# First layer's FFN: the gate applied to each expert's down product in a PSUM group of its own, not to the expert's input

## The chip, the cores and the metric

One Trainium2 chip (trn2), 8 cores. Every core runs the same program on two batch items of its own (16 batch items in all), with no exchange between cores. The metric is the device time in microseconds of the slowest core, as the median over runs. In this text TensorE is PE, VectorE is DVE, ScalarE is ACT, GpSimd is POOL, as in the rows.

## What is computed

A stack of six parts over x (16 x 256 x 128, float32), each on a layernorm of x and added to x: FFN 0, attention 0, FFN 0 again, FFN 1, attention 1, FFN 1 again. The change is in FFN 0, which is a mixture of 8 experts and a shared one:

```
logits = flat @ router_w.T
probs = softmax(logits);  topk_p, topk_i = top_k(probs, 2)
combine[t, topk_i] = topk_p / max(sum(topk_p), 1e-9)
out = sum over e of  (square(relu(flat @ w_fc[e].T)) @ w_proj[e].T) * combine[:, e]
out = out + square(relu(flat @ shared_fc.T)) @ shared_proj.T
x = x + 0.5 * out
```

All 8 experts are computed for every token; combine is zero for the six that are not chosen. w_fc[e] is 512 x 128, w_proj[e] 128 x 512.

## The kernel before

The program is a fixed list of instructions for each engine, with semaphores between them. PHASES is F0, A0, F0, F1, A1, F1, and each phase handles the core's two batch items one after the other, so there are four F0 items: (0,0), (0,1), (2,0), (2,1). They are called items 0 to 3 below. An item is 256 tokens (N = 256).

**An F0 item** is 18 units (NU0) of two chunks of 128 hidden values. Units 0 and 1 are the shared expert; then come four pairs of experts (PAIRS), 4 units a pair. Every float32 product is made of three matmuls on values split in a high and a low part (three(), L1257 to L1261: hi by hi, hi by lo, lo by hi). So a unit is 6 matmuls up, and 6 down. The steps of a unit c:

- PE: up (L1333), into one of three PSUM banks.
- ACT: r_f = relu (L728), h_f = square (L736).
- POOL: hhi, the high part (L606).
- DVE: hlo = h_f - hhi (lo_of, L1082 to L1085), an operation with two SBUF inputs.
- PE: down (L1351), five units later (LAG = 5), all 18 units of an item into one accumulator acc_of(it) in bank 3.

**The gate** goes in ahead of the experts. Since relu squared is homogeneous of degree two, relu(g x)^2 = g^2 relu(x)^2, the kernel multiplies the expert's input by the square root of its gate. gate0 (L963 to L1016) is 17 small steps on DVE; the square root is one operation of POOL between its steps 10 and 15 (sqrt_of, L579). Then for each pair q: gated_x (L585 to L595) makes xe on POOL from xn and the gate, four operations 128x128; turn_xe (L1291) transposes them on PE, four transposes; ACT makes xehi (L718), DVE xelo (L1078); the pair's ups read these. TURN_XE = {0: 0, 3: 1, 6: 2, 10: 3} gives the unit after which pair q is turned. The first pair of an item is made by POOL in the last units of the item before (it == 0), or at the item's start. Only units 0 and 1 read the ungated xthi and xtlo.

**The end of an item:** ACT copies the accumulator out (acc_out, L687), PE transposes it (turn_acc, L1318), DVE adds it to x (x_add, L954). In the item that follows these steps stand at the units ACC_OUT = 4, TURN_ACC = 5, X_ADD = 5; the next item's layernorm, transposes, router and gates follow at the units XN, TURN_XN, XT_HI, ROUTE, GATE_DVE.

**Weights** come in pieces of 768 columns into four staging buffers (DMAs of SP's queue, L523); of each piece POOL makes the high part (pieces_hi, L559 to L572; for every second piece of FFN 1's weights ACT does, BY_ACT), DVE the low part (piece_lo, L914). In item 0 it is FFN 0's weights (12 pieces), in item 1 attention 0's (4), in items 2 and 3 FFN 1's (11). A stage is given back when the low part is made (w_lo).

**F1** works in 17 units. Its gates are spread over tokens by a matmul with a selection matrix (cb, L1448 to L1465, in the banks GATES = (4, 5, 7)) and multiplied by DVE onto the hidden values (L1133).

The order on each engine is written out by hand: each engine's f0_item() walks the units, and prepare() hangs the side work on unit numbers. Each engine works its list strictly in order, so whatever waits holds up everything behind it.

## Time and profile before

| | |
|---|---|
| median of 3 runs | 424.36 us (423.67 to 425.22) |
| the profiled execution, its own time | 424.17 us |
| its span on the slowest core (core 7) | 422.2 us |
| spans of the 8 cores | 417.9 to 422.2 us |
| busy: PE, DVE, ACT, POOL | 362.4, 298.8, 284.0, 235.9 us |
| mean granted clock, core 7 | 0.974 |

The span runs from the first to the last instruction of the profiled core; the execution's own time holds 2.0 us more. Busy time is the time with at least one instruction of the engine under way. A mean over the whole program says little here, as the six phases have different limits: F0 runs from about 9 to 95 us and from about 154 to 232 us, attention 0 between them, F1 from 229 to 300 and from 353 us on. The rows of the section on the trace are therefore given by stretch.

### The profile page before, as it was taken

The page shows a single profiled execution, that of the slowest core. Times are in us where ns is not written, and L with a number is a line of the kernel's source. Part 1 is how long each engine was busy: PE and PEld are TensorE (multiplying, and loading weights), DVE is VectorE, ACT ScalarE, POOL GpSimd, SP SyncE. Part 2 cuts the span into 40 slices and gives each one's busy share as a digit, 9 for nine tenths or more (in the row PEclk, how much of TensorE's full clock was granted, in tenths as well). Part 3 has the DMA queues.
Part 4 walks back from the last instruction along what each step waited for, and adds up shares of the span by engine and source line. Part 5 has one row for each costly group of instructions (what it writes and reads, how often), then busy time and mean ns, then how long its engine had stood idle before and what let it go on. Part 6 is the DMA issues. An engine that isn't in the chain of part 4 may idle for free.

```text
span 422.2 us, 8610 instructions; the slowest of 8 cores (417.9 to 422.2 us)
## 1 busy us (share of the span) xinstructions
PE 362.4 (86%) x2868; PEld 318.9 (76%) x2868; DVE 298.8 (71%) x882; ACT 284.0 (67%) x671; POOL 235.9 (56%) x351
## 2 busy tenths in 40 slices
PE   1386879999999978896997998999989989898996
PEld 1286868997776757795997987989756657797995
DVE  3678967947646573897699688674768876868753
ACT  1366567758878455883888666766778967676773
POOL 3899799924434346969873064235557751134053
PEclk9999999999999999997898999899969999999999
DMA  7626402100000000222110100000000000000000
GB/s 190 149 87 187 131 2 74 47 31 2 2 2 4 0 2 3 74 77 68 45 57 1 28 1 2 2 0 2 2 2 0 3 2 2 1 2 0 14 2 13
DMA packets 7853, 13.80 MB, mean 33 GB/s; under 512 B 1313, under 2 KB 4130, under 8 KB 7810
## 3 DMA queue, kind: packets, MB, share of 16 engines
q1 hardware_dynamic: 7810, 13.26, 11.4%
q8 instruction: 23, 0.38, 0.3%
q14 instruction: 20, 0.16, 0.1%
HBM read 12.99 MB, written 0.26 MB: 31 GB/s over the span
## 4 chain that ended last, share of the span: by engine, by line
PE 42%; POOL 20%; DVE 19%; issue 12%; ACT 4%; DMA 1%; SPq 0%; DVEq 0%; POOLq 0%; ACTq 0%
PE bank L1259 9%; PE bank L1260 8%; PE bank L1261 8%; POOL xe L593 7%; POOL hhi L606 7%; PE bank L1594 4%; DVE hlo L1085 3%; DVE h_f L1133 3%; PE bank L1617 3%; PE bank L1465 2%; POOL w0hi L572 2%; PE bank L1583 2%; DVE xn L942 2%; PE bank L1560 2%; DVE masked L1162 2%
## 5 line engine op out<-in xcount | busy, mean ns | idle before, releaser
L728 ACT ACTIVATE r_f<-bank 128x512 f32<-128x512 f32 (+1 forms) x140 | 82.2, 587 | 29.6 <-PE bank L1261 28.0
L1085 DVE TENSOR_TENSOR hlo<-h_f,hhi 128x512 fp32r<-128x512 f32 (+1 forms) x108 | 84.3, 794 | 13.0 <-POOL hhi L606 10.9
L666 POOL TENSOR_SCALAR probs<-probs,rsums 128x128 f32<-128x128 f32 (+1 forms) x128 | 51.1, 412 | 44.1 <-DVE rsums L1176 43.8
L609 POOL TENSOR_TENSOR hlo<-h_f,hhi 128x512 fp32r<-128x512 f32 x32 | 42.1, 1320 | 50.4 <-ACT hhi L744 50.4
L1133 DVE TENSOR_TENSOR h_f<-bank,r_f 128x512 f32<-128x512 f32 x64 | 43.9, 689 | 34.8 <-PE bank L1465 31.8
L826 ACT ACTIVATE probs<-masked,negmax 128x128 f32<-128x128 f32 (+1 forms) x128 | 53.5, 421 | 19.1 <-DVE negmax L1162 18.6
L744 ACT ACTIVATE hhi<-h_f 128x512 fp32r<-128x512 f32 (+1 forms) x68 | 42.0, 618 | 34.8 <-DVE h_f L1133 33.9
L606 POOL TENSOR_SCALAR hhi<-h_f 128x512 fp32r<-128x512 f32 x72 | 54.4, 762 | 14.6 <-ACT h_f L736 14.4
L1162 DVE CUSTOM_DVE_ANT_0 masked<-bank,consts 128x128 f32<-128x128 f32 (+1 forms) x128 | 36.0, 319 | 34.6 <-PE bank L1585 34.1
L736 ACT ACTIVATE h_f<-r_f 128x512 f32<-128x512 f32 x72 | 45.4, 632 | 5.5 <-DVE hlo L1085 3.9
L593 POOL TENSOR_SCALAR xe<-xn,gate 128x128 f32<-128x128 f32 x64 | 45.1, 715 | 2.1 <-DVE gate L1015 2.1
L1259 PE MATMUL bank<-xehi,w0hi 128*128 128x256 f32 x128 | 38.8, 303 | 7.8 <-DVE xelo L1078 5.3
L1259 PE MATMUL bank<-hhi,w0hi 128*128 128x256 f32 x144 | 43.0, 299 | 0.6 <-ACT acc_sb L693 0.6
L1259 PE MATMUL bank<-hhi,w1hi 128*128 128x256 f32 x132 | 42.1, 319 | 0.8 <-ACT acc_sb L693 0.8
L1260 PE MATMUL bank<-hlo,w0hi 128*128 128x256 f32 x144 | 41.2, 286 | 0.0
L1259 PE MATMUL bank<-xthi,w1hi 128*128 128x256 f32 x132 | 39.3, 298 | 2.1 <-DVE w1lo L917 2.1
L1261 PE MATMUL bank<-hhi,w0lo 128*128 128x256 f32 x144 | 41.1, 286 | 0.0
L1260 PE MATMUL bank<-xtlo,w1hi 128*128 128x256 f32 x132 | 38.0, 288 | 0.0
L1261 PE MATMUL bank<-xthi,w1lo 128*128 128x256 f32 x132 | 37.8, 286 | 0.0
L577 POOL TENSOR_TENSOR rstd<-var,nhalf 128x2 f32<-128x2 f32 x12 | 9.5, 792 | 50.5 <-DVE var L937 50.5
L1260 PE MATMUL bank<-hlo,w1hi 128*128 128x256 f32 x132 | 36.8, 279 | 0.0
L1261 PE MATMUL bank<-hhi,w1lo 128*128 128x256 f32 x132 | 36.8, 279 | 0.0
(162 smaller groups left out, 1072.2 us busy)
## 6 DMA issues: line engine op xcount, KB each, us to landing
stage<-in_w SPq DMA_DIRECT2D x23, 384.0 KB, 3.2
stage<-in_wqkv SPq DMA_DIRECT2D x4, 384.0 KB, 3.7
wout<-in_wout SPq DMA_DIRECT2D x1, 512.0 KB, 5.1
sel<-in_sel SPq DMA_DIRECT2D x1, 384.0 KB, 6.3
...
```

The source lines that it names most:

```text
L593: ins = nc.gpsimd.tensor_scalar(xe[:, q % 2, e, j, :], xn[:, it, j, :], gate[:, it, j, 2 * q + e:2 * q + e + 1], 1.0, ALU.mult, ALU.mult)
L606: nc.gpsimd.tensor_scalar(hi, h, 1.0, 1.0, ALU.mult, ALU.mult).then_inc(hi_made.by(g), 1)
L666: ins = nc.gpsimd.tensor_scalar(p, p, rsums[:, u % PR, t:t + 1], 1.0, ALU.mult, ALU.mult)
L728: nc.scalar.activation(r_f[:, g % RR, 0:n], bank[g % UPB][:, 0:n], func).then_inc(act_made.by(g), 1)
L736: nc.scalar.activation(h_f[:, g % HR, :], r_f[:, g % RR, :], ACT.Square).then_inc(h_made.by(g), 1)
L826: ins = nc.scalar.activation(dst, src, ACT.Exp, bias=negmax[:, u % PR, t:t + 1], scale=-1.0, accum_out=sums[:, u % PR, t:t + 1])
L1085: nc.vector.tensor_tensor(hlo[:, g % RING, 0:n], h_f[:, g % HR, 0:n], hhi[:, g % RING, 0:n].bitcast(F32), ALU.subtract).then_inc(lo_made.b ...
L1133: ins = nc.vector.tensor_tensor(h, bank[gate_bank(ph, it, c)][:], r, ALU.mult)
L1162: ins = nc.vector.tensor_tensor_reduce(out=MASKEDS[a.kind][:, u % MASKED_BUFS, cols], in0=bank[u % 2][:, cols], in1=mask[:, cols], scale=- ...
L1259: nc.tensor.matmul(o, whi, vhi, start=start, stop=False)
L1260: nc.tensor.matmul(o, whi, vlo, start=False, stop=False)
L1261: return nc.tensor.matmul(o, wlo, vhi, start=False, stop=stop)
```

## The change

The experts' ups now all read the ungated xthi and xtlo. The downs of two units (one expert, or the shared one) form a PSUM group of their own, in bank 3 or 4 in turn (GROUPS = 9 groups an item). DVE takes each group out: the shared one by a plain copy into acc_sb, each expert's by a multiplication with its gate (gated_of). POOL adds it to acc_sb in SBUF (sum_of_group). The gates reach the layout of the products (tokens along the free axis, the same value in all 128 partitions) as in F1: split in three bfloat16 parts (3 more steps of gate0 in place of the square root: 20 instead of 17), transposed (turn_cw), copied by ACT (cwt_of), spread by two matmuls for each pair with a selection matrix into bank 5 (spread), and copied to SBUF by DVE (spread_copy, 128x512). xe, xehi, xelo, sqrt_of, turn_xe and F0's acc_out are gone.

The side work of an item that follows an F0 item moves one unit later (BEHIND_F0, since()). In item 0 the gates' steps move from ahead of the first unit into units 0 to 4 (START_GATES), and five of FFN 0's weight pieces (0, 2, 5, 8, 11) go to ACT for their high part. The attention's tail issues a third up of item 2 (A_UPS). The x_add after item 1 moves from step 0 to step 1 of attention 0, the transpose from step 5 to 6. F1's first item after F0 uses only banks 5 and 7 for its first four units. SP loads ident_b and the new sel0 ahead of weight piece 4.

```
+BEHIND_F0 = 1
+START_GATES = {0: (1, 2, 3, 4), 1: (5, 6, 7, 8, 9), 2: (10, 11, 12, 13), 3: (14, 15, 16, 17), 4: (18, 19, 20)}
+TURN_GATES = {"F0": 0, "F1": 0, "A": 1, "start": 5}
+GATED = {2 * k + LAG + 2: k for k in range(GROUPS)}
+SPREAD = {4 * q + LAG + 2: q for q in range(PAIRS)}
+SPREAD_COPY = {4 * q + LAG + 3: q for q in range(PAIRS)}
-A_UPS = {"A0": (18, 20), "A1": (18, 20, 21)}
+A_UPS = {"A0": (18, 20, 21), "A1": (18, 20, 21)}
-GATE_SQRT = {("F0", "F0"): 13, ("A0", "F0"): 20}
...
-        BY_ACT = [i for i in range(*P1) if (i - P1[0]) % 2 == 0]
+        BY_ACT = [i for i in range(*P0) if i in (0, 2, 5, 8, 11)] + [i for i in range(*P1) if (i - P1[0]) % 2 == 0]
...
+            def sum_of_group(ph, it, k):
+
+                pool.wait_ge(gated_done.sem, gated_done.at(ph, it, k + 1))
+                if k > 1:
+                    pool.wait_ge(acc_summed.sem, acc_summed.at(ph, it, k - 1))
+                nc.gpsimd.tensor_tensor(acc_sb[:, it, :], acc_sb[:, it, :], gated[:, k % 2, :],
+                                        ALU.add).then_inc(acc_summed.sem, 1)
...
+                elif k == 16:
+                    ins = nc.vector.tensor_copy(g_parts[:, :, 0, :], gate[:])
...
+            def gated_of(ph, it, k):
+
+                dve.wait_ge(down_done.sem, down_done.at(ph, it, 2 * k + 2))
+                b = bank[group_bank(ph, it, k)]
+                if k == 0:
...
+                    nc.vector.tensor_copy(acc_sb[:, it, :], b[:, 0:N]).then_inc(gated_done.sem, 1)
+                    return
+                e = (k - 1) % 2
+                dve.wait_ge(spread_copied.sem, spread_copied.at(ph, it, (k - 1) // 2 + 1))
...
+                nc.vector.tensor_tensor(gated[:, k % 2, :], b[:, 0:N], gs[:, (k - 1) // 2 % 2, N * e:N * e + N],
+                                        ALU.mult).then_inc(gated_done.sem, 1)
+
+            def spread_copy(ph, it, q):
+
+                dve.wait_ge(spread_done.sem, spread_done.at(ph, it, q + 1))
+                nc.vector.tensor_copy(gs[:, q % 2, :], bank[SPREAD_BANK][:]).then_inc(spread_copied.sem, 1)
...
+            def spread(ph, it, q):
+
+                if q == 0:
+                    pe.wait_ge(cwt_ready.sem, cwt_ready.at(ph, it, 1))
+                if q or it:
+                    pe.wait_ge(spread_copied.sem, spread_copied.at(ph, it, q))
+                elif ph:
+                    pe.wait_ge(x_added.sem, x_added.at(ph - 1, 1, 1))
                 for e in range(2):
+                    mm = nc.tensor.matmul(bank[SPREAD_BANK][:, N * e:N * e + N], sel0[:, 2 * q + e, :], gt0[:, it, :],
+                                          start=True, stop=True)
+                mm.then_inc(spread_done.sem, 1)
...
+            def down_of_group(ph, it, c):
+                k, s = c // 2, slot(ph, it, c)
+                if c % 2 == 0:
...
+                    elif gated_done.past(ph, it, k - 1):
+                        pe.wait_ge(gated_done.sem, gated_done.at(ph, it, k - 1))
...
-                    if c < SHU:
-                        if ph == 0 or it:
-                            up_of_tokens(ph, it, c)
-                    else:
-                        q, n = divmod(c - SHU, PAIR_UNITS)
-                        if n == 0:
-                            pe.wait_ge(xe_lo.sem, xe_lo.at(ph, it, q + 1))
-                        e = n // (PAIR_UNITS // 2)
-                        up(ph, it, c, w0hi, w0lo, [(xehi[:, q % 2, e, :], xelo[:, q % 2, e, :])] * 2)
+                    if ph == 0 or it or c >= len(A_UPS["A0"]):
+                        up_of_tokens(ph, it, c)
```

How the orders of the engines move, at three places.

DVE, start of item 0, before: from the last steps of the gates (g_m, gate) over the low parts of weight pieces 2 and 3 (L917), xelo of the first pair, to the low part of unit 3.

```order
L1011 TENSOR_TENSOR g_m<-g_m,g_sq 128x16
L1013 TENSOR_TENSOR g_m<-g_m,g_sq 128x16
L1015 TENSOR_TENSOR gate<-g_m 128x16
L917 TENSOR_TENSOR w0lo<-stage,w0hi 128x768 x2
L1078 TENSOR_TENSOR xelo<-bank,xehi 128x512
L1085 TENSOR_TENSOR hlo<-h_f,hhi 128x512
L917 TENSOR_TENSOR w0lo<-stage,w0hi 128x768
L1085 TENSOR_TENSOR hlo<-h_f,hhi 128x512
L917 TENSOR_TENSOR w0lo<-stage,w0hi 128x768
L1085 TENSOR_TENSOR hlo<-h_f,hhi 128x512
```

The same place now: behind xtlo come the low parts of four pieces, and only then the gates (L1002 is their first step).

```order
L940 TENSOR_TENSOR w0lo<-stage,w0hi 128x768 x4
L1002 TENSOR_REDUCE g_l<-bank 128x16
L1004 TENSOR_REDUCE g_s<-g_l 128x2
L1006 TENSOR_TENSOR g_e<-g_l,g_s 128x16
L1008 TENSOR_REDUCE g_s<-g_x 128x2
L1010 RECIPROCAL g_s<-g_s 128x2
L1012 TENSOR_TENSOR g_p<-g_x,g_s 128x16
L1015 MAX g_mx<-g_p 128x8 x2
L1017 TENSOR_TENSOR g_s<-g_mx 128x2
L1019 TENSOR_SCALAR g_s<-g_s 128x2
L1021 RECIPROCAL g_s<-g_s 128x2
L1133 TENSOR_TENSOR hlo<-h_f,hhi 128x512
```

The pieces stand ahead of the gates, no xelo stands ahead of the first hlo, and the first hlo follows step 9 of the gates instead of the whole of them and the first pair.

POOL, start of item 2, behind attention 0, before: the square root, then xe and hhi in turn.

```order
L582 TENSOR_TENSOR g_sq<-g_w,phalf 128x4
L593 TENSOR_SCALAR xe<-xn,gate 128x128 x6
L606 TENSOR_SCALAR hhi<-h_f 128x512
L593 TENSOR_SCALAR xe<-xn,gate 128x128 x2
L606 TENSOR_SCALAR hhi<-h_f 128x512
L593 TENSOR_SCALAR xe<-xn,gate 128x128 x2
L606 TENSOR_SCALAR hhi<-h_f 128x512
L593 TENSOR_SCALAR xe<-xn,gate 128x128 x2
L606 TENSOR_SCALAR hhi<-h_f 128x512 x3
```

The same place now; the first row is the last of attention 0's.

```order
L700 TENSOR_SCALAR probs_106<-probs_106,rsums 128x192
L647 TENSOR_SCALAR hhi<-h_f 128x512 x6
L623 TENSOR_SCALAR w1hi<-stage 128x768
L628 TENSOR_TENSOR rstd<-var,nhalf 128x2
L647 TENSOR_SCALAR hhi<-h_f 128x512 x3
L635 TENSOR_TENSOR acc_sb<-acc_sb,gated 128x256
L647 TENSOR_SCALAR hhi<-h_f 128x512 x2
L635 TENSOR_TENSOR acc_sb<-acc_sb,gated 128x256
```

The six xe ahead of the first hhi and the square root are gone; the first sum of a group stands behind the ninth hhi.

DVE, in item 1, between the statistics of the next item's layernorm and its xtlo, before:

```order
L1085 TENSOR_TENSOR hlo<-h_f,hhi 128x512
L917 TENSOR_TENSOR wqkv_lo<-stage,wqkv_hi 128x768
L1085 TENSOR_TENSOR hlo<-h_f,hhi 128x512
L942 TENSOR_SCALAR xn<-x,mv,rstd 128x128 x2
L1078 TENSOR_TENSOR xelo<-bank,xehi 128x512
L1085 TENSOR_TENSOR hlo<-h_f,hhi 128x512 x2
L917 TENSOR_TENSOR wqkv_lo<-stage,wqkv_hi 128x768
L948 TENSOR_TENSOR xtlo<-bank,xthi 128x256
```

The same place now, with the shared group's copy (acc_sb), a pair's spread gates (gs) and a group's product (gated):

```order
L1133 TENSOR_TENSOR hlo<-h_f,hhi 128x512
L1108 COPY acc_sb<-bank 128x256
L1133 TENSOR_TENSOR hlo<-h_f,hhi 128x512
L1123 COPY gs<-bank 128x512
L965 TENSOR_SCALAR xn<-x,mv,rstd 128x128 x2
L1133 TENSOR_TENSOR hlo<-h_f,hhi 128x512
L940 TENSOR_TENSOR wqkv_lo<-stage,wqkv_hi 128x768
L1117 TENSOR_TENSOR gated<-bank,gs 128x256
L1133 TENSOR_TENSOR hlo<-h_f,hhi 128x512
```

One xelo gives way to a copy of 256, a copy of 512 and, further on, a product of 256 for every second unit; none of the three has two SBUF inputs.

## Rows read from the trace of the kernel before

**Rows 1.** The page, part 4: the chain that ended last, by engine.
```profile
PE 42%; POOL 20%; DVE 19%; issue 12%; ACT 4%; DMA 1%; SPq 0%; DVEq 0%; POOLq 0%; ACTq 0%
```

**Rows 2.** Windows, core 7: length; busy (count) of PE, PEld, DVE, ACT, POOL; clock; DMA.
```profile
9.10:59.50 50.40, 33.99 (x238) 31.86 (x239) 39.92 (x88) 26.02 (x47) 44.95 (x53) 1.00 0.46 125
59.50:89.50 30.00, 28.70 (x235) 27.47 (x234) 24.22 (x35) 23.27 (x41) 27.49 (x35) 1.00 0.18 54
89.50:95.80 6.30, 6.30 (x51) 5.53 (x50) 0.03 (x1) 3.16 (x6) 0.00 (x0) 1.00 0.00 0
153.60:165.00 11.40, 9.17 (x79) 7.96 (x78) 5.03 (x25) 4.85 (x11) 4.43 (x10) 1.00 0.00 1
165.00:197.40 32.40, 26.33 (x210) 25.21 (x209) 26.77 (x57) 24.48 (x44) 28.18 (x37) 0.98 0.20 62
197.40:232.00 34.60, 31.10 (x234) 30.13 (x234) 29.26 (x58) 27.48 (x47) 23.80 (x33) 0.89 0.13 41
232.00:265.90 33.90, 30.85 (x250) 29.30 (x250) 25.60 (x56) 21.93 (x38) 12.67 (x12) 0.95 0.04 9
```

**Rows 3.** Waits of VectorE, 9.1 to 59.5 us: waiting <- releaser: total, times, longest.
```profile
DVE w0lo L917 <- POOL w0hi L572: 3.1, 3, 1.7
DVE xelo L1078 <- ACT xehi L718: 3.0, 1, 3.0
DVE hlo L1085 <- POOL hhi L606: 2.2, 3, 1.1
```

**Rows 4.** Waits of VectorE, 59.5 to 89.5 us.
```profile
DVE wqkv_lo L917 <- POOL wqkv_hi L572: 2.7, 2, 1.9
DVE hlo L1085 <- POOL hhi L606: 2.1, 4, 0.9
```

**Rows 5.** Waits of VectorE, 165.0 to 197.4 us.
```profile
DVE hlo L1085 <- POOL hhi L606: 4.7, 6, 1.1
```

**Rows 6.** Waits of VectorE, 197.4 to 232.0 us.
```profile
DVE hlo L1085 <- POOL hhi L606: 1.9, 3, 0.9
```

**Rows 7.** Single lines: count, duration ns min/median/max, first and last start, forms.
```profile
L593 POOL TENSOR_SCALAR xe<-xn,gate x64: 362/372/1790, 16.1 to 213.0; 128x128 f32<-128x128 f32 x64
...
L606 POOL TENSOR_SCALAR hhi<-h_f x72: 610/618/1322, 19.6 to 228.1; 128x512 fp32r<-128x512 f32 x72
...
L572 POOL TENSOR_SCALAR w0hi<-stage x12: 826/1266/1617, 7.6 to 45.2; 128x768 fp32r<-128x768 f32 x12
...
L1085 DVE TENSOR_TENSOR hlo<-h_f,hhi x108: 408/686/1452, 21.4 to 415.7; 128x512 fp32r<-128x512 f32 x104, 128x256 fp32r<-128x256 f32 x4
...
L1078 DVE TENSOR_TENSOR xelo<-bank,xehi x16: 674/678/692, 20.7 to 219.5; 128x512 fp32r<-128x512 f32 x16
...
L1008 DVE TENSOR_TENSOR g_m<-consts,g_if x4: 174/176/177, 15.1 to 188.3; 128x16 f32<-128x16 f32 x4
```

**Rows 8.** Windows of L1085 (hlo) and of L917 (w0lo) alone, 9.1 to 59.5 us.
```profile
9.10:59.50 50.40, 15.72 (x18) 1.00 0.46 125
...
9.10:59.50 50.40, 12.93 (x12) 1.00 0.46 125
```

**Rows 9.** The page, part 5: xe on POOL: count, busy, mean ns, idle before.
```profile
L593 POOL TENSOR_SCALAR xe<-xn,gate 128x128 f32<-128x128 f32 x64 | 45.1, 715 | 2.1 <-DVE gate L1015 2.1
```

**Rows 10.** Single lines, as rows 7: two nearest operations of the added kinds.
```profile
L609 POOL TENSOR_TENSOR hlo<-h_f,hhi x32: 1260/1297/1876, 245.0 to 414.9; 128x512 fp32r<-128x512 f32 x32
...
L1191 DVE TENSOR_TENSOR x<-bank,x x4: 403/415/423, 145.9 to 361.4; 128x256 f32<-128x256 f32 x4
```

**Rows 11.** Two short windows, all engines.
```profile
200.00:205.00 5.00, 5.00 (x34) 5.00 (x34) 3.30 (x5) 3.69 (x7) 4.99 (x8) 0.73 0.20 63
215.00:230.00 15.00, 12.36 (x104) 11.86 (x103) 14.65 (x32) 13.70 (x23) 7.91 (x10) 1.00 0.05 15
```

**Rows 12.** Timeline of VectorE at the start of item 2: start, us, what, idle before.
```profile
162.06 0.42 DVE L1191 TENSOR_TENSOR x<-bank,x 128x256 f32<-128x256 f32 x1 [4.16 <-PE bank L1560]
...
164.35 0.69 DVE L1085 TENSOR_TENSOR hlo<-h_f,hhi 128x512 fp32r<-128x512 f32 x1 [0.53 <-POOL hhi L606]
```

More of the change, by code:

```diff
@@ L221, with turn_gates_at, since, gated_group @@
 PT_ACT = {"A0": ((), (13, 14, 15)), "A1": ((2, 5, 8, 11, 14), (2, 5, 8, 11, 13, 14, 15))}
+def turn_gates_at(ph, it):
+    prv = preceding(ph, it)
+    return TURN_GATES["start" if prv is None else PHASES[ph] if is_ffn(prv) else "A"]
 def route_kind(ph, nxt):
     return (PHASES[ph], PHASES[nxt[0]]) if is_ffn(nxt) else None
+def since(ph, it, c):
+    prv = preceding(ph, it)
+    return c - BEHIND_F0 if is_ffn(prv) and PHASES[prv[0]] == "F0" else c
+def gated_group(ph, it, c):
+    if PHASES[ph] == "F0" and c in GATED:
+        return ph, it, GATED[c]
+    prv = preceding(ph, it)
+    if is_ffn(prv) and PHASES[prv[0]] == "F0" and c + NU0 in GATED:
+        return *prv, GATED[c + NU0]
+    return None
+def pair_spread(ph, it, c):
+    if PHASES[ph] == "F0" and c in SPREAD_COPY:
+        return ph, it, SPREAD_COPY[c]
+    prv = preceding(ph, it)
+    if is_ffn(prv) and PHASES[prv[0]] == "F0" and c + NU0 in SPREAD_COPY:
+        return *prv, SPREAD_COPY[c + NU0]
+    return None
 def late(u, lag, ph, it):
@@ L381, in build @@
         GATES = (4, 5, 7)
+        SPREAD_BANK = 5
+        gate_banks, before_in = {}, {}
+        for q, kind in enumerate(PHASES):
+            if kind == "F1":
+                last = {}
+                for i in range(BATCHES):
+                    for c in range(1, NU1):
+                        b = (5, 7)[c % 2] if PHASES[q - 1] == "F0" and i == 0 and c <= 4 else GATES[(c + 1 + 16 * i) % 3]
+                        gate_banks[q, i, c] = b
+                        before_in[q, i, c] = last.get(b)
+                        last[b] = q, i, c
         def acc_of(it):
@@ L636, in ffn_item @@
                     parts_of_unit(ph, it, c)
+                if PHASES[ph] == "F0" and not is_ffn(nxt):
+                    for k in (6, 7, 8):
+                        sum_of_group(ph, it, k)
             def attention_item(ph, it):
@@ L763, in tail @@
                     if not a.early:
-                        for n, (name, i) in enumerate(a.prelude):
-                            if n == LAG:
-                                acc_out(ph, it)
+                        for name, i in a.prelude:
                             job_act(nxt[0], a, 0, name, i)
@@ L1092, in prepare @@
                     y_of(prv[0], ATTENTION[PHASES[prv[0]]], 1)
+                pair = pair_spread(ph, it, c)
+                if pair:
+                    spread_copy(*pair)
+                group = gated_group(ph, it, c)
+                if group:
+                    gated_of(*group)
+                if (ph, it) == (0, 0):
+                    for k in START_GATES.get(c, ()):
+                        gate0(0, 0, k)
+                c = since(ph, it, c)
                 if c == X_ADD and is_ffn(prv):
@@ L1119, in f0_item @@
                 lo_of(ph, it, NU0 - 1)
+                if not is_ffn(following(ph, it)):
+                    for k in (6, 7, 8):
+                        if k == 7:
+                            spread_copy(ph, it, 3)
+                        gated_of(ph, it, k)
                 tail(ph, it)
@@ new lines, in spread_at, with turn_cw @@
+            def spread_at(ph, it, c):
+                if PHASES[ph] == "F0" and c in SPREAD:
+                    spread(ph, it, SPREAD[c])
+                prv = preceding(ph, it)
+                if is_ffn(prv) and PHASES[prv[0]] == "F0" and c + NU0 in SPREAD:
+                    spread(*prv, SPREAD[c + NU0])
+            def turn_cw(ph, it):
+                pe.wait_ge(gate_dve.sem, gate_dve.at(ph, it, gate_dve.per[PHASES[ph]]))
+                if (ph, it) == (0, 0):
+                    pe.wait_ge(dma_sel0, 32)
+                if PHASES[ph] == "F0":
+                    turned = bank[MISC][0:3 * E0, 0:P].bitcast(BF16)
+                    for j in range(BT):
+                        mm = nc.tensor.transpose(turned[:, j * P:(j + 1) * P], g_parts[:, j, :, :].rearrange("p k e -> p (k e)"),
+                                                 ident_b[:])
+                    mm.then_inc(cw_turned.sem, 1)
+                    return
@@ L1733 @@
     sel[:, 16, :] = np.eye(P)
+    for e in range(E0):
+        for part in range(3):
+            sel[part * E0 + e, 17 + e, :] = 1
     import ml_dtypes
-    sel = sel.reshape(P, 17 * P).astype(ml_dtypes.bfloat16)
+    sel = sel.reshape(P, (17 + E0) * P).astype(ml_dtypes.bfloat16)
     arrays = {
```

255 lines of the change are left out of this document (117 added, 138 removed), and 4 rows, old and new, of the table GATE_DVE.

## Prediction

> Difference that a measurement of this kernel can tell: about 0.3%, 1.3 us.
>
> **What bounds it now.** The chain of waits comes first [rows 1]: PE holds 42% of it, POOL and DVE 20% and 19%. POOL's share is the thing to see, since it is busy only 56% of the span. The windows say where [rows 2]. I cut the four F0 items by the end of DVE's last hlo of each: A 9.1 to 59.5 (item 0), B 59.5 to 89.5 (item 1), E 165.0 to 197.4 (item 2), F 197.4 to 232.0 (item 3). They are 147.4 us together. POOL is busy 44.95 of 50.4, 27.49 of 30.0, 28.18 of 32.4 and 23.80 of 34.6 us there; DVE 39.9, 24.2, 26.8 and 29.3, so 120.2 us, and idle 27.2. PE takes 235 matmuls in 30.0 us in B, 0.122 us each at 96% busy, so an item's 216 matmuls alone would take 26.4 us: PE is near its limit in B, not in the others.
>
> The waits of DVE name POOL: 3.1 us for the weights' high parts and 2.2 for hhi in A, 2.7 and 2.1 in B, 4.7 in E, 1.9 in F [rows 3 to 6]. The single lines [rows 7] show more than waiting. xe takes 0.37 us at the median and up to 1.79, hhi 0.62 up to 1.32, hlo 0.69 up to 1.45, while xelo, which reads one operand from PSUM, is 0.67 to 0.69 always. So POOL's operations and DVE's with two SBUF inputs stretch one another. In A, 18 hlo took 15.7 us where 18 x 0.686 is 12.3, and 12 weight low parts 12.9 [rows 8] where some 11.4 would do: 0.95 each, estimated from hlo's 0.686 at 512 columns and 0.408 at 256.
>
> So F0 is bound by POOL and DVE working in turn (hhi, hlo, weight pieces, xe), with gaps for the gates at the start of items.
>
> **The change, part by part.**
>
> *POOL.* It loses 21, 12, 15 and 12 xe in A, B, E and F (0.372 us each undisturbed [rows 7], 0.715 as they run [rows 9], so 15.0, 8.6, 10.7 and 8.6 us), the square roots, and in A four weight pieces of 1.27 (the fifth lies before 9.1 us). It gains 5, 8, 5 and 8 sums 128x256 with two SBUF inputs. The nearest row is POOL's two-input operation of 512 at 1.30 us [rows 10]; I take half, 0.65, between 0.37 (an xe, 128 wide) and 1.30. POOL's busy share then goes from 0.89 to about 0.5 in A, 0.92 to 0.82 in B, 0.87 to 0.6 in E, and stays near 0.6 in F.
>
> *DVE.* It loses 5, 4, 3 and 4 xelo of 0.68. It gains for an item: one copy of 256, eight products of 256 at 0.415 (a row of the same shape, PSUM with SBUF [rows 10]), and four copies of 512 from PSUM, which I price as xelo, 0.68, between 0.415 and 0.69. Six of an item's nine groups and three copies fall inside its own stretch: 0.41 + 5 x 0.415 + 3 x 0.68 = 4.5 us; the other 1.9 go to the next one. Five more small gate instructions an item at 0.176 [rows 7] are 0.9, twice in A, once in E. With POOL less busy the stretching shrinks: 4.9 us too much in A for hlo and weights, of which I take off 1.8 to 2.1; 0.3 in B, 0.8 in E, none in F. New busy time: A 39.9 - 3.4 + 4.5 + 1.8 - 2.1 = 40.7; B 24.2 - 2.7 + 1.9 + 4.5 - 0.3 = 27.6; E 26.8 - 2.0 + 4.5 + 0.9 - 0.8 = 29.4; F 29.3 - 2.7 + 1.9 + 4.5 = 33.0. Together 130.7, so 10.5 us more than now.
>
> *DVE's idle time.* This decides. Of A's 10.5 us, 3.0 was the wait for the first xehi [rows 3]; it goes. Of the waits for POOL I take away two thirds in A and E, where POOL's share falls by a third or more (3.5 and 3.1), and one third in B and F (1.6 and 0.6). In F another 1.7 goes: in 200 to 205 us DVE is busy 3.30 of 5.00 while PE, fully busy, gets 34 matmuls through at a granted clock of 0.73 [rows 11], a mix of 1.2 and 2.4 GHz that followed PE's wait for item 3's first xe; no up waits for a gate now. Left: A 4.0, B 4.2, E 2.5, F 3.0. That DVE can run so full is seen in 215 to 230, 14.65 of 15.0 [rows 11]. Stretches: 44.7, 31.8, 31.9, 36.0, together 144.4, so **-3.0 us**.
>
> *Start of item 2.* The first hlo stands at 164.35, behind xelo. Now it stands behind DVE's add of attention 0's last product, whose wait for PE ends at 162.06, done 162.48 [rows 12]. The gates are ready before that and ACT's square of unit 0 no longer stands behind xehi, but ACT's cwt and PE's turn_cw do wait behind PE's last attention products. 164.35 - 162.48 = 1.9, taken as **-2.0** with the third up already made.
>
> *End of item 1.* DVE is idle from 89.5 to 95.8 while PE is full [rows 2], so products 6 to 8 hide there. Behind the last down stand a product and a sum (0.42 + 0.65) ahead of the turned transpose, which has moved a step later: **+0.2**. If PE's prelude were shorter, 1.1.
>
> *Start of F1.* Three products and a copy, 1.9 us, now stand among F1's first units, where DVE is busy 25.6 of 33.9 and PE 30.9 [rows 2]. A third of it: **+0.6**; bounds 0 and 1.9. The pair of gate banks and the unit's delay of the side work (BEHIND_F0) I cost at nothing: their cover is PE's 91% there; without it a unit, 2 us.
>
> *PE, ACT, SP.* PE loses 16 transposes and gains 8 spread and 2 gate matmuls an item, less than a microsecond either way at 0.12. ACT loses four xehi and acc_out, gains one small copy, and in A five pieces; it is busy 26.0 of 50.4. SP issues two small DMAs ahead of weight piece 4, whose stage is free only after the first low part, so they are covered.
>
> Sum: -3.0 - 2.0 + 0.2 + 0.6 = -4.2 us, against the profiled execution's own 424.17 (span 422.2, 0.2 below the median): **420.0 us**.
>
> **Bounds.** The sum at 0.37 or 1.30 for 26 POOL sums moves POOL by -7 or +17 us; the lower end makes up 3 us at most, the upper brings POOL back to 0.9 in B and with it case 3. All idle left at 5 us in place of 13.7 gives 411. Own range of the forecast: 415.5 to 424.
>
> **Rivals.**
>
> 1. *The turn-taking stays the bound and DVE's new work is free*, as none of it has two SBUF inputs. Then the stretches change by what leaves the turn: A -21 x 0.372 - 4 x 0.83 + 5 x 0.65 = -7.8, B -12 x 0.372 + 8 x 0.65 = +0.7, E -15 x 0.372 + 5 x 0.65 = -2.3, F +0.7: -8.7, with the other terms -9.9, **414.3**. For it: POOL's 27.5 of 30.0 in B. Against: DVE would need 130.7 of 138.7 us, 94%. The Trainium skill (SBUF — State Buffer, section SBUF: two separate sides) states this as an exclusive lock of a port pair, held for the whole instruction, for a DVE operation with two SBUF inputs against POOL. The trace agrees that such operations stretch and xelo does not, but not with the whole instruction: in B 18 x (0.686 + 0.618) + 12 x 0.372 + 4 x 0.83 = 31.3 us of them, without the low parts, fitted in 30.0.
>
> 2. *The early ups are held.* PE meets the gates' transpose at unit 5 of item 0, and DVE makes the gates only between four pieces and the hlo of units 0 to 3. If PE stands there as long as it stood for xe, A gains 3 less and item 2 nothing: 420.0 + 3 + 2.0 = **425.0**, no change.
>
> 3. *DVE becomes the bound with its gaps as they are (slower).* DVE works in order; hlo still waits for hhi, and products wait for spread gates. If only xehi's 3.0 us goes and the stretching stays, the stretches are 130.7 + 3.2 + 24.2 = 158.1, +10.7, with the other terms +9.5: **433.7**. It decides from 17.9 us of idle on (147.4 + 1.2 - 130.7); now it is 27.2. For it: DVE's share was 79 to 85% in each stretch, and 130.7 at 83% is 157. Against: most of that idle names POOL, which gets lighter.
>
> **How the numbers follow.** Forecast 0.47 (0.03 of it within 0.3%), rival 1 0.21, rival 2 0.11 (0.09 within, 0.02 slower), rival 3 0.21. Faster by over 0.3%: 0.44 + 0.21 = 0.65; within: 0.12; slower: 0.23. Range 409 to 430: down to the case of little idle, up to half of rival 3.
>
> **What would show it.** xe, xelo, xehi rows gone; hlo's mean in A below 0.80 us; DVE's busiest stretches above 88%; POOL's sums near 0.65; no clock below 1.00 around the start of item 3; item 2's first hlo at least 2 us nearer to the last masked score. Wrong if DVE's share in A and B stays at 80% (rival 3), or if POOL and hlo shrink while DVE has slack (rival 1).

## The result, and the profile after

The change took 441.15 us (440.65 to 442.42, four runs) beside 424.27 for the kernel before: a ratio of 1.040, 95% interval 1.0371 to 1.043. Forecast were 420.0 and a range of 409 to 430. In several of the kernels below the cores of one die, or of both, ran some executions at a lower granted clock and took longer; a time here is the median of the other executions, and a kernel that had none gets no time.

The profiled execution's slowest core is core 1, span 438.9 us. The windows, cut as [rows 2] by the end of VectorE's last hlo of each item, answer to A, B, E and F there (length; busy time and count of PE, PEld, DVE, ACT, POOL; clock; DMA):

```profile
9.10:59.40 50.30, 38.20 (x246) 35.12 (x247) 42.00 (x103) 28.34 (x51) 27.35 (x32) 0.90 0.45 127
59.40:96.20 36.80, 30.69 (x219) 28.53 (x219) 26.19 (x46) 20.52 (x34) 23.78 (x30) 0.91 0.14 44
170.20:206.40 36.20, 30.49 (x219) 27.98 (x218) 29.91 (x68) 24.83 (x45) 20.92 (x27) 0.91 0.19 55
206.40:247.60 41.20, 32.10 (x213) 29.43 (x212) 32.76 (x67) 24.79 (x41) 21.95 (x29) 0.84 0.12 34
sum 164.50, PE 131.48 PEld 121.06 DVE 130.86 ACT 98.48 POOL 93.99; mean PE 32.87 PEld 30.27 DVE 32.72 ACT 24.62 POOL 23.50
```

The four stretches are 164.5 us, before 147.4: A 50.3 (50.4 before), B 36.8 (30.0), E 36.2 (32.4), F 41.2 (34.6). These 17.1 us are the whole loss. VectorE is busy 130.9 us in them, where 130.7 was forecast. It is idle 33.6, where 13.7 was forecast and 27.2 stood before. POOL is light, 94.0 us of work for 124.4 before, and still it is POOL that VectorE waits for. VectorE's waits in A, B, E and F, to be set against [rows 3 to 6] (waiting <- releaser: total, times, longest; left out are ScalarE's high parts of weights, 0.4 in A and 0.5 in E, for which 0.7 in F stood before):

```profile
DVE w0lo L940 <- POOL w0hi L623: 4.2, 5, 1.3
DVE hlo L1133 <- POOL hhi L647: 2.1, 3, 1.2
...
DVE hlo L1133 <- POOL hhi L647: 7.0, 7, 1.2
DVE wqkv_lo L940 <- POOL wqkv_hi L623: 4.7, 3, 2.0
...
DVE hlo L1133 <- POOL hhi L647: 3.1, 4, 1.2
DVE w1lo L940 <- POOL w1hi L623: 2.0, 2, 1.3
...
DVE hlo L1133 <- POOL hhi L647: 5.1, 5, 1.2
DVE w1lo L940 <- POOL w1hi L623: 4.0, 2, 2.0
```

What POOL does meanwhile stands in its and VectorE's timelines of a piece of B (start, us, what, idle before):

```profile
75.75 0.84 POOL L623 TENSOR_SCALAR wqkv_hi<-stage 128x768 fp32r<-128x768 f32 x1
78.55 1.12 POOL L635 TENSOR_TENSOR acc_sb<-acc_sb,gated 128x256 f32<-128x256 f32 x1 [1.96 <-DVE gated L1117]
79.64 1.20 POOL L647 TENSOR_SCALAR hhi<-h_f 128x512 fp32r<-128x512 f32 x2
...
78.06 0.41 DVE L1117 TENSOR_TENSOR gated<-bank,gs 128x256 f32<-128x256 f32 x1
78.39 0.67 DVE L1133 TENSOR_TENSOR hlo<-h_f,hhi 128x512 fp32r<-128x512 f32 x1
78.99 0.41 DVE L971 TENSOR_TENSOR xtlo<-bank,xthi 128x256 fp32r<-128x256 f32 x1
80.29 1.09 DVE L1133 TENSOR_TENSOR hlo<-h_f,hhi 128x512 fp32r<-128x512 f32 x1 [0.89 <-POOL hhi L647]
```

POOL stands idle for 1.96 us before the sum because the product is not there, adds for 1.12, and only then makes the high part that VectorE wants next; VectorE waits 0.89 us. So each waits for the other. The sum's and the product's single lines, and between them what POOL waited for ahead of the sums:

```profile
L635 POOL TENSOR_TENSOR acc_sb<-acc_sb,gated x32: 724/919/1122, 37.6 to 257.1; 128x256 f32<-128x256 f32 x32
...
  DVE gated L1117: 61.7, 32
...
L1117 DVE TENSOR_TENSOR gated<-bank,gs x32: 408/415/426, 37.1 to 256.6; 128x256 f32<-128x256 f32 x32
```

TensorE's granted clock is lower than before in all four stretches (0.90, 0.91, 0.91 and 0.84 for 1.00, 1.00, 0.98 and 0.89), so a slower TensorE is a rival for the cause. Two cores of this same execution speak against it, core 1 first and core 6 behind it, at the end of item 3:

```profile
232.00:247.60 15.60, 10.86 (x56) 9.69 (x54) 13.98 (x34) 8.39 (x15) 5.99 (x8) 0.68 0.00 1
...
232.00:247.60 15.60, 10.09 (x60) 8.62 (x59) 13.98 (x34) 8.80 (x15) 5.99 (x8) 0.83 0.01 1
```

The clock is 0.68 on the one and 0.83 on the other, VectorE's and POOL's busy times are the same to the last digit, and item 3's last hlo ends at 247.6 us on both.

### The profile page after: what moved, and what is told of

The parts are those of the page before. It is cut to its first block, busy times and chain, and to the rows that moved or that the text cites. A ratio compares the mean times of both kernels' runs of the same rounds, so it can differ in the third digit from the quotient of the medians.

```text
span 438.9 us, 8611 instructions; the slowest of 8 cores (436.1 to 438.9 us)
## 1 busy us (share of the span) xinstructions
PE 374.5 (85%) x2844; PEld 324.8 (74%) x2844; DVE 312.5 (71%) x938; ACT 281.1 (64%) x660; POOL 204.7 (47%) x309
## 4 chain that ended last, share of the span: by engine, by line
PE 39%; DVE 16%; issue 15%; POOL 6%; ACT 3%; DVEq 0%; POOLq 0%; ACTq 0%
PE bank L1315 8%; PE bank L1316 7%; PE bank L1317 7%; PE bank L1682 4%; POOL hhi L647 3%; DVE h_f L1194 3%; PE bank L1705 3%; DVE hlo L1133 3%; PE bank L1552 2%; PE bank L1671 2%; PE bank L1648 2%; DVE masked L1223 2%; PE bank L1673 2%; DVE xn L965 2%; POOL probs L700 1%
## 5 line engine op out<-in xcount | busy, mean ns | idle before, releaser
L753 ACT ACTIVATE r_f<-bank 128x512 f32<-128x512 f32 (+1 forms) x140 | 82.0, 586 | 45.7 <-PE bank L1317 44.7
L1133 DVE TENSOR_TENSOR hlo<-h_f,hhi 128x512 fp32r<-128x512 f32 (+1 forms) x108 | 81.9, 758 | 17.0 <-POOL hhi L647 14.9
L647 POOL TENSOR_SCALAR hhi<-h_f 128x512 fp32r<-128x512 f32 x72 | 51.7, 728 | 22.1 <-ACT h_f L761 22.1
L1315 PE MATMUL bank<-hhi,w0hi 128*128 128x256 f32 x144 | 47.2, 327 | 14.6 <-DVE gated L1117 12.8
L635 POOL TENSOR_TENSOR acc_sb<-acc_sb,gated 128x256 f32<-128x256 f32 x32 | 29.5, 921 | 61.7 <-DVE gated L1117 61.7
L1223 DVE CUSTOM_DVE_ANT_0 masked<-bank,consts 128x128 f32<-128x128 f32 (+1 forms) x128 | 36.0, 319 | 29.9 <-PE bank L1673 29.4
L1315 PE MATMUL bank<-xthi,w0hi 128*128 128x256 f32 x144 | 46.1, 320 | 1.3 <-ACT r_f L753 1.3
L1315 PEld LDWEIGHTS bank<-hhi,w0hi 128*128 128x128 f32 x144 | 30.5, 212 | 20.8 <-DVE hlo L1133 10.7
L1317 PE MATMUL bank<-xthi,w0lo 128*128 128x256 f32 x144 | 44.5, 309 | 0.0
L1316 PE MATMUL bank<-xtlo,w0hi 128*128 128x256 f32 x144 | 44.4, 309 | 0.0
L1316 PE MATMUL bank<-hlo,w0hi 128*128 128x256 f32 x144 | 43.5, 302 | 0.0
L1317 PE MATMUL bank<-hhi,w0lo 128*128 128x256 f32 x144 | 43.3, 301 | 0.0
```

Source lines behind the costliest of these rows:

```text
L647: nc.gpsimd.tensor_scalar(hi, h, 1.0, 1.0, ALU.mult, ALU.mult).then_inc(hi_made.by(g), 1)
L753: nc.scalar.activation(r_f[:, g % RR, 0:n], bank[g % UPB][:, 0:n], func).then_inc(act_made.by(g), 1)
L1133: nc.vector.tensor_tensor(hlo[:, g % RING, 0:n], h_f[:, g % HR, 0:n], hhi[:, g % RING, 0:n].bitcast(F32), ALU.subtract).then_inc(lo_made.b ...
L1223: ins = nc.vector.tensor_tensor_reduce(out=MASKEDS[a.kind][:, u % MASKED_BUFS, cols], in0=bank[u % 2][:, cols], in1=mask[:, cols], scale=- ...
L1315: nc.tensor.matmul(o, whi, vhi, start=start, stop=False)
L1316: nc.tensor.matmul(o, whi, vlo, start=False, stop=False)
```

## The experiments

**Theories.** *A:* POOL has lost its lead. The sum of group k stands in POOL's list at unit 2k+7 ahead of that unit's high part, and waits for VectorE's product, which stands at VectorE's step 2k+7. Before, nothing of this kind stood between two high parts, and POOL could run ahead by the ring of four `h_f`. *B:* two banks for the groups hold TensorE to within two groups of VectorE, and everything behind it. *C:* VectorE has too much to do and keeps its gaps whatever the order (the prediction's third rival). Later a fourth theory was needed: that the sums' own work on POOL costs.

**1. late_sums.** Sums three units later, with a third product buffer:

```
+SUM_AT = {k: u for k, u in zip(range(1, GROUPS), (12, 14, 16, 18, 20, 22, 23, 24))}
+SUMMED = {u: k for k, u in SUM_AT.items()}
...
-                    group = gated_group(ph, it, c)
-                    if group and group[2]:
+                    group = summed_group(ph, it, c)
+                    if group:
```

> The change with POOL's eight sums three units later in its list (unit 2k+10 in place of 2k+7 for groups 1 to 6, 23 and 24 for the last two) and a third buffer for the gated products, so that a sum no longer stands ahead of the high part that VectorE wants next. Theory A (POOL has lost its lead): the sum of group k waits for VectorE's product of group k, and the high parts behind it, of the units and of the weights, come late; VectorE's waits for POOL's high parts of units fall from 17.3 us in the four stretches to the 10.9 us of before or under, those for the weights' high parts from 15.8 to about 6, and the time from 441.2 to 425 to 431. Theory B (two group banks hold TensorE back): TensorE still waits for the product of the group two back, and the time stays within 2 us of 441.2. Theory C (VectorE has too much to do, and its gaps come with any order): 438 to 442.

433.0 us, a ratio of 1.0216 to the kernel before (1.0148 to 1.0285). VectorE's waits for the units' high parts fell from 17.3 to 2.6 us, those for the weights' (POOL's and ScalarE's together) stayed at 15.8: theory A holds for the first and was wrong on the second, and the time stayed 2 us above its 425 to 431. Stretches 48.2, 33.7, 32.6 and 39.8, together (windows, as above)

```profile
sum 154.30, PE 125.49 PEld 115.68 DVE 131.89 ACT 98.35 POOL 102.30; mean PE 31.37 PEld 28.92 DVE 32.97 ACT 24.59 POOL 25.57
```

So VectorE is idle 22.4 us in place of 33.6. The wait was worth 8.1 us of time.

**2. three_banks, both.** A third bank in the groups' turn:

```
-            return 3 + gated_done.at(ph, it, k) % 2
+            j = GROUPS * it + k
+            return {15: 4, 16: 3, 17: 4}.get(j) or (3, 4, 7)[j % 3]
```

> The change with a third PSUM bank (7) in the turn of the groups, so that TensorE's down products of a group wait for the product of the group three back and not two back. Theory B (two banks hold TensorE back): its waits for the gated product, 12.8 us in the four stretches, go to near 0, ScalarE's for the ups (39.8 us) fall by about as much, and the time falls by 6 to 12 us, to 429 to 435. Theory A (POOL has lost its lead): TensorE's waits were slack behind a late VectorE; they move to other rows of TensorE, and the time stays within 2 us of 441.2. Theory C: within 2 us as well.

> The two together: late sums and a third group bank. Theory A: as the late sums alone within 2 us, 424 to 431. Theory B: as the third bank alone within 2 us. If each releases the other (POOL's lead is worth little while TensorE cannot run ahead, and the reverse), this one is faster than either alone by over 3 us and could reach 420 to 424. Theory C: 438 to 442.

442.9 and 432.9 us. TensorE's wait for products halved over the whole program (12.8 to 6.3 us; it did not go to near 0) and the time did not fall, with or without late sums. So theory B's gain of 6 to 12 us is out. That TensorE waits there because the rest is late fits this, but is argued.

**3. sum_alone, no_sum.** What is left of the sum's cost when the wait is taken away, and when the sum itself is. Both leave out adding the experts' products. With the wait go VectorE's wait for a free product buffer and the accumulator's turn behind the last sum. The edit of sum_alone:

```
-                pool.wait_ge(gated_done.sem, gated_done.at(ph, it, k + 1))
...
-                nc.gpsimd.tensor_tensor(acc_sb[:, it, :], acc_sb[:, it, :], gated[:, k % 2, :],
-                                        ALU.add).then_inc(acc_summed.sem, 1)
+                nc.gpsimd.tensor_tensor(scratch[:], scratch[:], consts[:, 0:N], ALU.add).then_inc(acc_summed.sem, 1)
```

> The change with POOL's sums reading a buffer of their own and the constants in place of the gated product, at the same places of POOL's list and without any wait for VectorE; the experts' products are left out of the result, and the accumulator's turn waits for the last gated product. It keeps the work of the sums (some 0.9 us each, 32 of them) and takes the wait for VectorE away. Theory A: the wait was the cost, not the work: 425 to 431, like the late sums. Theory B: within 2 us of 441.2. If the sum's own duration (0.92 us against the 0.65 of the prediction) is what hurts, 437 to 441 too, and leaving the sums out would be needed to see it.

> The change without POOL's sums at all: the gated products are written and nothing adds them (the experts' part is missing from the result), and the accumulator's turn waits for the last gated product. Against the run in which the sums only read a buffer of their own (432.4 us) it prices the work of the sums. If the wait for VectorE was all of POOL's share in the loss, it stands within 1.5 us of 432.4. If POOL's work and what it costs the other engines count too (POOL was 84% busy in the second item with late sums, and the high parts of the weights still came late by 5.5 us there), it falls by a further 2 to 5 us, to 427.5 to 430.5.

431.9 and 422.4 us. No_sum stands at 0.9944 of the kernel before (0.9922 to 0.9967). So the wait costs 9.2 us (8.1 by the late sums), and the bare work of 32 sums 9.5 (from sum_alone) to 10.6 (from late_sums), where 2 to 5 were expected. The windows of no_sum, core 2, B and the sum of the four, and behind them that of the line of hlo alone, in no_sum and then in late_sums:

```profile
56.10:86.30 30.20, 28.37 (x228) 26.64 (x226) 25.35 (x46) 21.93 (x36) 19.14 (x23) 1.00 0.19 53
...
sum 143.50, PE 120.77 PEld 111.45 DVE 125.35 ACT 97.83 POOL 75.55; mean PE 30.19 PEld 27.86 DVE 31.34 ACT 24.46 POOL 18.89
...
sum 143.50, DVE 52.78; mean DVE 13.20
```

```profile
sum 154.30, DVE 57.96; mean DVE 14.49
```

Without sums VectorE's busy time is 6.5 us less than with late ones, for the same number of instructions (282), and 5.2 of that is hlo; its idle time is 18.2 us for 22.4. The products and the spread copies, which read PSUM, do not change (20.3 us with late sums, 20.4 without). The sums' durations in late_sums run from 0.716 to 1.443 us, median 0.740. So POOL's sums and VectorE's operations of two SBUF inputs hold each other up. The Trainium skill (GPSIMD Engine Reference, section 4.1, Engine selection) puts elementwise work on VectorE and calls two-input operations on POOL about twice as slow. This case agrees: the same add took 0.74 us at the median on POOL in late_sums and 0.42 on VectorE (experiment 5 below), 1.8 times.

**4. late_act, late_act_behind, turn_6.** late_act is late_sums with less work for VectorE (ScalarE copies the spread gates). late_act_behind is late_act with the item's end a unit later. turn_6 is the change itself with item 0's turn of the gates, the second rival's place, a unit later.

```
-                nc.vector.tensor_copy(gs[:, q % 2, :], bank[SPREAD_BANK][:]).then_inc(spread_copied.sem, 1)
+                nc.scalar.activation(gs[:, q % 2, :], bank[SPREAD_BANK][:], ACT.Copy).then_inc(spread_copied.sem, 1)
```
```
-BEHIND_F0 = 1
+BEHIND_F0 = 2
```
```
-TURN_GATES = {"F0": 0, "F1": 0, "A": 1, "start": 5}
+TURN_GATES = {"F0": 0, "F1": 0, "A": 1, "start": 6}
```

> Late sums, and ScalarE instead of VectorE copies the spread gates out of PSUM (16 copies of 0.68 us off VectorE, 2.7 us a stretch). Theory C for the rest of the loss (VectorE is the engine that bounds the stretches, its gaps staying as they are): the four stretches shorten by about 11 us less the part that ScalarE hands on, and the time goes from 433.0 to 423 to 427. If the rest of the loss is at the item's boundary and in the weights' high parts that come late (VectorE's gaps grow as its work shrinks), the time stays within 3 us of 433.0.

> As the one before, and the steps behind an item of the first FFN (turn of the accumulator, add to x, statistics, the next item's routing) one unit later again, two in place of one. TensorE waited 5.7 us for the last sum in two turns with late sums. If that wait is on the path, the time falls by 1 to 3 us against the one before; if it only moves, within 1 us.

> The change as it is, with the first item's turn of the gates at TensorE's unit 6 in place of 5, one unit closer to the spread that needs it. TensorE waited 6.8 us there for VectorE's gates (the second rival's place). If that wait delays the first stretch, A falls from 50.3 us by 1 to 3 and the time to 438 to 440; if VectorE bounds A anyway, within 1 us of 441.2.

late_act: 430.7 and 433.6 us in two runs, for 433.0 with the copies on VectorE. The 16 copies are 11 us of VectorE's work; its busy time in the four stretches fell by 6.0 us (131.9 to 125.9) and its idle time grew by 3.9 (22.4 to 26.3). So the 6 to 10 us that theory C gave this run did not come: with sums on POOL most of what VectorE gains goes into its gaps. late_act_behind: 429.4 (429.2 to 430.8), which is 1.3 and 4.2 us below the two runs of late_act, too wide apart to size it. For turn_6 no time is given; on its core 6 (clock 0.965) the stretches are 49.8, 36.8, 36.2 and 41.2, those of the change to 0.5 us. TensorE's wait for the gates is 6.8 us in the change and 5.8 here: the unit took away 1.0 of it and A shortened by 0.5. What the rest of that wait costs is not shown.

**5. one_input, dve_sum.** The first stands in for each sum with three POOL instructions of one input (the experts' products are not added); the second gives the sums to VectorE, one unit behind the product.

```
+                for n in range(3):
...
+                    nc.gpsimd.tensor_scalar(scratch[:], consts[:, 0:N], 1.0, 1.0, ALU.mult, ALU.mult).then_inc(acc_summed.sem, 1)
```
```
-                nc.gpsimd.tensor_tensor(acc_sb[:, it, :], acc_sb[:, it, :], gated[:, k % 2, :],
+                nc.vector.tensor_tensor(acc_sb[:, it, :], acc_sb[:, it, :], gated[:, k % 2, :],
```

> As the run with sums that read a buffer of their own (432.4 us), each sum replaced by three instructions of one input over 128x256 (same place, no wait for VectorE, nothing added to the result): POOL is as long at work or longer, but reads one operand. If POOL's and VectorE's two-input instructions hold each other up, VectorE's busy time in the four stretches falls from 136.8 us towards the 125.4 of no sums, and the time to 423 to 427. If it is POOL's time that costs, the time stays at 430 to 434.

> The change with its eight sums an item by VectorE, each one unit behind its product, and none on POOL. Without sums the time was 422.6; VectorE gets 32 instructions of some 0.42 to 0.68 us, 13 to 22 us in all. If VectorE bounds the stretches (the third rival of the prediction) the time is 435 to 443; if only the part counts that its gaps don't hide (18 us idle in the four stretches without sums), 427 to 434.

one_input did not separate the two: the three instructions took about 2 us together and not 0.9, so POOL was busy 124 to 126 us, and the one time of 435.7 us mixes more work with another kind. Two things can be read from it. hlo is 56.4 and 57.2 us on cores 7 and 2, nearer to late_sums' 58.0 than to no_sum's 52.8, so instructions of one input on POOL lengthen it as well. And those instructions themselves run from 0.39 to 1.12 us. dve_sum: 429.2 us (two runs), 12 below the change. Its windows' sum, and its sum's line:

```profile
sum 150.50, PE 122.67 PEld 112.78 DVE 137.17 ACT 98.00 POOL 74.05; mean PE 30.67 PEld 28.20 DVE 34.29 ACT 24.50 POOL 18.51
...
L1111 DVE TENSOR_TENSOR acc_sb<-acc_sb,gated x32: 407/420/844, 40.4 to 246.0; 128x256 f32<-128x256 f32 x32
```

VectorE is busier than in any kernel before it, 137.2 us, and idle least, 13.3. Its 11.8 us more than without sums cost 6.8 us of time; POOL's 29.5 us of sums (late_sums, whole program) had cost 10 and the wait for the products 8 to 9.

**6. Fewer sums.** The products are written over the spread gates, the first pair's into the accumulator; POOL adds two pairs an item in sums of 128x512, and TensorE adds the rest by turning five pieces into one PSUM group:

```
+                both = acc_sb[:, 1:3, :].rearrange("p e n -> p (e n)")
+                nc.gpsimd.tensor_tensor(both, both, gs[:, (PAIRS * it + k) % 3, :], ALU.add).then_inc(acc_summed.sem, 1)
...
+                        for j in range(BT):
+                            mm = nc.tensor.matmul(bank[b][:, j * P:(j + 1) * P], part[:, j * P:(j + 1) * P], ident,
...
```

> Late sums, with fewer of them: the products of a pair of experts are written over their spread gates (three such buffers), the first pair's straight into the accumulator, POOL adds the second and the third pair with one sum each of 128x512, and TensorE adds what is left by turning five pieces into one PSUM group at the item's end, in place of one piece. POOL's sums go from 32 of some 0.96 us (31 us) to 8 of about 1.3 us (10 us); TensorE gets 8 more turns an item at 0.27 us, 2.2 us. Without any sum the time was 422.6, with late ones 433.0. If the work of the sums costs in proportion to POOL's time in them (a third stays), 426 plus up to 2 for the turns: 425 to 428. If it is the count of waits or the boundary that costs and not POOL's time, within 2 us of 433.

> As the one before, with the spread gates copied out of PSUM by ScalarE in place of VectorE. With late sums that was worth 2.3 us in the undisturbed runs (433.0 to about 430.7). If VectorE is nearer to being the bound now that POOL is lighter, 3 to 6 us below the one before, at 421 to 424; otherwise 1 to 3 below.

> As the one before (spread copies by ScalarE), and the steps behind an item two units late in place of one. With eight sums an item that gave 1.3 us. Here no sum of POOL stands between the last product and the turn any more: within 1.5 us of the one before, either way.

> As the run with ScalarE's copies and pairs, but POOL adds the fourth pair too (12 sums of 128x512 in all) and TensorE turns three pieces and not five. If POOL's time is what costs, 1 to 3 us slower than with five pieces (4 more sums of 1.3 us, and one of them between the last product and the turn, against 16 turns of 0.27 fewer); if TensorE's turns cost more, faster by 1 to 2.

429.0, 427.1 and 430.8 us for the first three; pairs_pool has no time and settles nothing. The last of the three missed its expectation: a second unit's delay cost 3.7 us, where at most 1.5 were allowed, and why is open. (The 426.5 us that an expectation below gives for pairs_pe rests on fewer runs; over eight it is 427.1.) The stretches of pairs_pe are 144.7 us on core 3, as short as forecast, and yet it ends behind the kernel before: behind item 3's last hlo it takes 194.3 us, for 190.2 before. Its second FFN starts late. The timeline of TensorE there, core 3:

```profile
227.93 0.66 PE L1395 MATMUL bank<-ident_b,parts 128*96 128x128 bf16 x4 [2.25 <-DVE parts L1127]
...
228.72 0.41 PE L1331 MATMUL bank<-hlo,w0hi 128*128 128x256 f32 x1
```

And two windows of the same core (the clock is the third figure from the end):

```profile
229.00:233.50 4.50, 4.50 (x21) 3.87 (x21) 1.55 (x4) 1.13 (x3) 1.26 (x1) 0.50 0.00 0
234.00:240.00 6.00, 5.40 (x46) 5.02 (x45) 3.89 (x7) 3.91 (x7) 0.53 (x1) 1.00 0.01 3
```

TensorE stood 2.25 us for the gates of the next phase (and 1.78 us for a product, until 224.4, shortly before) and then ran at a granted clock of 0.50, the lower level of 1.2 GHz, 21 matmuls in 4.5 us; at 1.00 it did 46 in 6.0. The next two runs turn these gates at unit 1 (`"F1": 1` in `TURN_GATES`):

> The version with pairs and ScalarE's copies (426.5 us in the undisturbed runs), with the turn of the second FFN's gates behind an item of the first at unit 1 in place of 0 in that phase. TensorE waited 2.25 us for VectorE's last gate step at unit 0, and ran its next 25 matmuls at 0.41 us each and not 0.28. If that wait and the clock behind it are the 6 us by which the stretch from item 3 to the second attention is longer than before, the time falls to 421 to 424; if TensorE only waits elsewhere, within 1 us of 426.5.

> The same with the spread copies left on VectorE (429.1 before): 424 to 427 if the turn of the gates is the cause, within 1 us of 429 if not.

425.2 (ratio 1.0014, 0.9988 to 1.0039) and 428.5 us. Windows of 224 to 246 us, pairs_pe_f1 first and pairs_pe behind it:

```profile
224.00:246.00 22.00, 19.19 (x158) 17.93 (x159) 17.46 (x37) 12.71 (x22) 6.16 (x8) 1.00 0.06 13
```

```profile
224.00:246.00 22.00, 18.03 (x127) 16.57 (x127) 13.69 (x28) 10.13 (x17) 4.03 (x5) 0.84 0.05 13
```

TensorE's wait at this turn is 0.84 us for 2.25, the clock stays at 1.00, which is 2.4 GHz, and 158 matmuls get through for 127, but the program gains 1.9 us and not the 6 of the reckoning. With the copies on VectorE the later turn gives 0.5 (429.0 to 428.5), which its expectation counted as none.

**7. dve_sum_act, pairs_by_dve.** No sum on POOL, copies by ScalarE, the later turn of the gates; with eight sums and with two.

> The eight sums on VectorE, one unit behind their products, with ScalarE copying the spread gates and the second FFN's gates turned at unit 1 behind an item of the first. VectorE's busy time in the four stretches is that of the sums alone (137 us) less 11 us of copies, 126 us. If VectorE's time is what is left, 422 to 425; if the gains don't add (its gaps for the weights' high parts grow instead), 426 to 429.

> The version with pairs, ScalarE's copies and the later turn of the gates (425.2 us in the undisturbed runs), with its two sums an item of 128x512 by VectorE and none on POOL. POOL loses 8 sums of 1.4 us that stood beside VectorE's two-input instructions (1.4 to 1.5 us each there); VectorE gets 8 of 0.7 to 1.0 us. If POOL's sums still cost a third of their time, and VectorE's less: 422 to 425. If TensorE bounds now (30.2 us busy in 31.2 of the second stretch), within 1 us of 425.2.

423.3 us (421.3 to 424.0, eight runs), a ratio of 0.9955, interval 0.9933 to 0.9977: the one version of the plan that computes everything and is faster than the kernel before. pairs_by_dve: 424.3, ratio 0.9988 (0.9975 to 1.0), no difference. The windows of dve_sum_act, core 6, A, B, E, F and sum:

```profile
9.10:55.50 46.40, 34.85 (x227) 31.91 (x227) 39.78 (x103) 28.03 (x51) 23.10 (x27) 0.93 0.48 135
55.50:86.20 30.70, 28.76 (x228) 26.82 (x228) 28.46 (x49) 22.98 (x41) 20.88 (x23) 1.00 0.18 53
161.40:193.20 31.80, 26.10 (x195) 23.95 (x194) 28.57 (x69) 23.83 (x44) 16.79 (x22) 0.95 0.23 64
193.20:228.90 35.70, 31.31 (x238) 28.94 (x237) 33.77 (x70) 27.90 (x47) 16.97 (x20) 0.95 0.14 39
sum 144.60, PE 121.02 PEld 111.62 DVE 130.58 ACT 102.75 POOL 77.74; mean PE 30.26 PEld 27.91 DVE 32.64 ACT 25.69 POOL 19.43
```

VectorE is busy 130.6 and idle 14.0 us, nearly the 130.7 and 13.7 that the prediction had put down for the change, in a kernel in which POOL waits for none of VectorE's products. That the busy time agrees is chance: here VectorE makes 32 sums that the forecast had on POOL, and not the 16 copies. Against dve_sum the copies and the later turn together gave 5.9 us, and in experiment 6 the copies alone gave 1.9 and 3.3 (429.0 to 427.1, 428.5 to 425.2). So once POOL's sums are few or gone, VectorE's own time counts, and theory C holds for what is left.

## Why the prediction was wrong

- **POOL's sums: priced too low.** 0.65 us each was taken, the change's mean is 0.92 and its median 0.919 (0.724 to 1.122). The effect on VectorE's operations of two SBUF inputs was put at nothing. Measured, the bare sums cost 9.5 to 10.6 us of time. The bound of 1.30 us a sum had been carried over to the third rival, by POOL's share coming back to 0.9 in B; its share is 0.65 there. The cost came another way, in part by POOL's operations and VectorE's of two SBUF inputs side by side (6.5 us of VectorE's busy time with late sums).
- **VectorE's busy time: right in sum.** 42.0, 26.2, 29.9 and 32.8 us for 40.7, 27.6, 29.4 and 33.0. The product (0.415) and the spread copy (0.678) came as priced. The agreement of the sums, 130.9 and 130.7, is luck in two ways: A came 1.3 over and B 1.4 under, and no_sum shows 125.4 us for VectorE without any sum. So the forecast had VectorE's own operations some 5 us too long, and lacked some 5 us by which the sums lengthen them.
- **VectorE's idle time: the step that failed.** "Of the waits for POOL I take away two thirds in A and E [...], and one third in B and F", because POOL gets lighter. POOL did get lighter and the waits rose, for the units' high parts from 10.9 to 17.3 us and for the weights' (ScalarE's among them) from 6.5 to 15.8. The step read POOL's lateness as load. It did not look at what the new sum waits for and what stands behind it in POOL's list, although the order of the instructions shows the sum ahead of the high part. Late sums, which move only that and give the products a third buffer, gave 8.1 us back. In F another 1.7 us had been taken off because no up would wait for a gate and the clock would stay up. The low clock at the start of item 3 (0.73 at 200 to 205 us) did go, 1.00 at 206.4 to 212.0; it came back later in the item, 0.84 over all of F, and F's idle time is 8.4 us for 3.0.
- **Start of item 2: right.** From VectorE's last pair of masked scores to the first hlo it is 13.2 us, before 15.1: -1.9 for -2.0, and the first hlo follows the add of attention 0's last product at once, as forecast.
- **End of item 1 and start of F1: small, as forecast.** The piece behind VectorE's last hlo of item 1 (96.2 to 101.9, before 89.5 to 95.8) is 5.7 us for 6.3, so -0.6 for +0.2; the start of F1 (247.6 to 281.9) is 34.3 for 33.9, so +0.4 for +0.6. The two group banks, costed at nothing, cost nothing that a third bank could recover; the unit's delay was not tried without.
- **The rivals.** The third had the right side and engine pair: 433.7 with VectorE's gaps as they were. The gaps became longer than that, 33.6 us for 24.2, and this was no rival's mechanism. The second rival's wait exists (6.8 us at the gates' turn); the turn a unit later shortened it by 1.0 and A by 0.5. Its price is open but small: dve_sum_act has the turn where the change has it, and its A is 46.4 us for the forecast 44.7. The first (turn-taking alone, VectorE's work free) let the stretches shorten as POOL's load falls; that load fell by 30.4 us and they grew by 17.1. Its sum for B, 31.3 us in 30.0, adds durations of rows that overlap: four hlo in a row take 2.49 us at 229.5 and not 4 x 0.686, and six xe 2.10 at 158.0 and not 6 x 0.372. By the distances of their starts (0.60, 0.59, 0.35 and 0.80 us) it is about 29 us, an estimate, so that sum does not show that the two engines overlap.

Not settled: how the cost of a bare sum splits between POOL's time and the operations side by side, since one_input changed both; and why late sums left the weights' high parts as late as before (15.8 us) while with no sums they were 11.1. The last 3.3 us between 420.0 and dve_sum_act's 423.3 have a place but no cause: its four stretches are the forecast's to 0.2 us, but from item 1's last hlo to the end of item 2's first it is 75.2 us (75.5 before, 1.8 less forecast), and behind item 3's last hlo 192.6 (190.2 before, 0.6 more forecast).
